# Three spans of tokens instead of two in a one-layer language tower, with batch 0 projected head by head

## The chip, the cores and the metric

The kernel runs on one core of a Trainium2 chip as a single launch. The metric is the device time of that launch in microseconds. Before the change it took 641.9 us (median of three runs, 639.36 to 642.07).

## The reference, cut to what matters

The input is 8 batches of 512 token ids. One layer: a token embedding that is multiplied by one of 100 matrices of 64x64, chosen by the token's rule; layernorm; attention with 8 heads of rank 32 over 512 tokens; layernorm; a gate that picks 2 of 8 experts of width 128.

```python
# x: (8, 512) ids; D = 64, 100 rules, H = 8 heads, R = 32, 8 experts of 128
h = einsum('bsd,bsde->bse', base[x], rule_transform[token_rules[x]])
n = layernorm(h)
q = einsum('btd,hrd->bhtr', n, Q); k = einsum('bud,hrd->bhur', n, K)
attn = softmax(einsum('bhtr,bhur->bhtu', q, k) / sqrt(D))
h = h + einsum('bhtd,hde->bte', einsum('bhtu,bud->bhtd', attn, n), VO)
n = layernorm(h)
w = softmax of the top 2 of (n @ Wg + bg + bias), zero elsewhere
y = einsum('teh,ehd->ted', relu(einsum('td,edh->teh', n, W1) + b1), W2) + b2
h = h + einsum('ted,te->td', y, w)
```

## The kernel before, in words

**Tokens by rule.** The 4096 tokens are sorted by rule so that TensorE can multiply 64 of them at a time by one 64x64 matrix. That is done in two spans: batches 0 and 1 (8 chunks of 128 tokens), and batches 2 to 7 (24 chunks). For each span GpSimd's queue (POOL) fetches table rows by id (`fetch`, one indirect DMA per chunk), VectorE (DVE) works out the position of each token (`look`, `starts`, `slots`, which ends with `pos_ok`; `tile_rules`), POOL scatters the rows to DRAM in sorted order (`place`, one indirect DMA per chunk), the sorted rows are loaded two groups at a time (`load_pair`), TensorE (PE) transposes a group of 512 rows and multiplies it (`turn`, `apply`; in the later order the items `rT` and `rule`), the result goes to DRAM (`store_group`), and POOL gathers it back in token order (`bring`, one indirect DMA per chunk of a batch, which ends with `y_loaded`). The first span has 15 groups, the second 19.

**Attention.** Per batch: `layernorm`, `xT` (transpose, split in a high and a low part), `proj` (four products of 512 columns for queries and keys, each copied by ScalarE (ACT) as the high part and subtracted by DVE as the low part), `stack` (24 DMAs that put high, low and high rows of each head under each other, 96 rows), score tiles (96x128 by 512, 32 per batch) of which DVE takes the maximum of each row (L849), the negated maxima turned to a row (`mt`, `negm`) and sent by DMA as row 97 (`max_row`), the transposed scores again with that row (`st`, L1041), exp on ACT, and the product with the values (PV, L1069), `vo` and then the experts (`xT2`, `gate`, `up`, `down`, `back`).

**The order.** Everything after the first span runs in steps (b, k) with b from -2 to 8 and 16 steps k to a batch. In step 16b+k PE does two `st` tiles for the next step, one or two score tiles, the PV products of batch b, and then the items that `aux_at(b, k)` lists, written to two PSUM banks in turn (`ring`): an item waits until the one two places before it was drained. `s_units` says which score tiles stand in a step: tile pair j in step j - 12, so they run 12 steps ahead of `st`. `N_AT` says in which step DVE starts a layernorm, `R_AT` where the second span's groups stand (up to three a step from step (0, 0)). Below a step of batch 0 is called by its k, and step 16 is the first of batch 1. All engines are in order: a waiting instruction holds up everything behind it on its engine.

The maximum of a score tile frees one of two banks, so PE can be at most two score tiles ahead of DVE:

```python
if n >= 2:
    pe.wait_ge(S["mx_done"], n - 1)
```

Loads and stores of the first span's groups are issued by SyncE's queue (SP), those of the second by POOL. SP also issues the stacks and the rows of maxima; for batch 0 ACT issues the keys' half of the stack (L552). In SP's loop the row of maxima of the first heads of the next batch stands behind two stacks of the batch after it: `stack(b + 2, 0)`, `stack(b + 2, 1)`, `max_row(b + 1, 0)`.

## Time and profile before

| | us |
|---|---|
| time, median of 3 runs | 641.9 |
| the profiled execution's own time | 639.52 |
| its span, first to last instruction | 637.7 |
| PE, DVE, ACT, POOL busy in the span | 516.8, 410.2, 285.8, 240.7 |
| first exp of batch 0's attention | about 121 |
| first PV product of batch 0, 1, 2, 3 | 125.7, 207.3, 257.6, 307.7 |
| batches 3, 4, 5, 6, from one first PV to the next | about 54.2 each |

A row of the timeline gives the start of a run of instructions and how long it lasts; the span is split into the fill (until batch 0's first PV product), the batches, and a tail. `PEclk` is the granted TensorE clock: 1.00 is 2.4 GHz and 0.50 is 1.2 GHz.

### The profile page before, as it was taken

How to read it: one execution, taken by the hardware profiler on the slowest of the kernel's cores; microseconds unless marked ns; L12 is line 12 of the kernel's file. 1: busy time of each engine (PE TensorE's matmuls, PEld its weight loads, DVE VectorE, ACT ScalarE, POOL GpSimd, SP SyncE). 2: the span in 40 equal slices, each digit the busy share in tenths (PEclk: the TensorE clock that was granted, in tenths of full speed). 3: DMA queues.
4: the chain of work that ended last, by engine and by line, in shares of the span. 5: the costliest groups of instructions: out<-in, count | busy, mean ns of one | idle time of the engine just before them, and what ended most of it. 6: DMA issues, size and time to landing. Idle time of an engine off the chain costs nothing.

```text
span 637.7 us, 9098 instructions
## 1 busy us (share of the span) xinstructions
PE 516.8 (81%) x2604; PEld 273.5 (43%) x2604; DVE 410.2 (64%) x970; ACT 285.8 (45%) x548; POOL 240.7 (38%) x395
## 2 busy tenths in 40 slices
PE   0179235988798969999999999999998999979490
PEld 0048212555444325455445445444543544446240
DVE  5636867732149748898689598778667747356530
ACT  0114010265555444655555546555654565642250
POOL 5775376432257303113322241331323225228414
PEclk9999855598999979999999999999998999997876
DMA  8736209333921624314204404220440000000000
GB/s 242 289 92 160 55 27 205 100 99 79 233 42 27 162 51 112 88 43 96 63 2 100 109 2 92 68 51 10 92 109 1 2 11 9 2 1 10 0 9 8
DMA packets 21774, 47.03 MB, mean 74 GB/s; under 512 B 6240, under 2 KB 11552, under 8 KB 21664
## 3 DMA queue, kind: packets, MB, share of 16 engines
q1 hardware_dynamic: 15392, 32.23, 21.0%
q0 software_dynamic: 4752, 8.20, 5.3%
q10 hardware_dynamic: 1584, 6.03, 2.9%
q8 instruction: 24, 0.39, 0.3%
q14 instruction: 22, 0.18, 0.1%
HBM read 9.97 MB, written 11.01 MB: 33 GB/s over the span
## 4 chain that ended last, share of the span: by engine, by line
PE 61%; DVE 16%; POOL 6%; issue 6%; DMA 4%; ACT 3%; SPq 2%; ACTq 0%; POOLq 0%; DVEq 0%
PE bank L1069 16%; PE bank L1057 11%; PE bank L1041 8%; PE bank L942 5%; PE bank L1027 5%; PE bank L1008 4%; DVE mx L849 4%; POOL ctxT L434 3%; PE bank L1002 2%; PE bank L1003 2%; DVE r_sb L867 2%; DMA ks<-qk_l 2%; POOL r_sb L503 2%; PE bank L933 1%; DVE ln_s L769 1%
## 5 line engine op out<-in xcount | busy, mean ns | idle before, releaser
L849 DVE TENSOR_REDUCE mx<-bank 128x1 f32<-128x512 f32 x256 | 170.8, 688 | 88.6 <-PE bank L1057 85.6
L503 POOL TENSOR_TENSOR r_sb<-r_sb 128x256 f32<-128x256 f32 (+2 forms) x192 | 99.7, 519 | 288.0 <-DVE r_sb L884 187.9
L560 ACT ACTIVATE prob<-bank 128x512 f32<-128x512 f32 x256 | 138.6, 596 | 52.5 <-PE bank L1041 52.1
L1069 PE MATMUL bank<-prob,xa 128*64 128x512 f32 x512 | 139.9, 625 | 0.0
L1057 PE MATMUL bank<-ks,qs 96*128 96x512 f32 x256 | 121.9, 484 | 12.6 <-DVE mx L849 11.4
L1057 PEld LDWEIGHTS bank<-ks,qs 96*128 96x128 f32 x256 | 50.7, 199 | 129.6 <-issue 107.6
L1041 PE MATMUL bank<-qs,ks 97*128 97x512 f32 x256 | 88.6, 427 | 0.7 <-DMA qs<-negm 0.4
L600 ACT ACTIVATE r_sb<-bank,stay 128x512 f32<-128x512 f32 x64 | 43.2, 687 | 67.6 <-PE bank L1003 67.4
L1041 PEld LDWEIGHTS bank<-qs,ks 97*128 97x128 f32 x256 | 43.5, 192 | 19.2 <-issue 13.0
L1069 PEld LDWEIGHTS bank<-prob,xa 128*64 128x64 f32 x512 | 25.5, 136 | 44.5 <-issue 41.5
L942 PE MATMUL bank<-r_sb,eT 128*64 128x64 f32 (+1 forms) x544 | 40.6, 231 | 2.8 <-ACT y_out L580 1.8
L450 POOL DMA_INDIRECT hbuf<-y_sorted,pos x32 | 30.8, 961 | 25.3 <-DMA y_sorted<-y_out 16.2
L942 PEld LDWEIGHTS bank<-r_sb,eT 128*64 128x64 f32 x544 | 35.9, 143 | 9.6 <-issue 4.0
L434 POOL DMA_INDIRECT ctxT<-in_table,ids x32 | 33.6, 1049 | 13.8 <-issue 9.4
L1027 PEld LDWEIGHTS bank<-stay,ctxT 128*128 128x128 f32 x256 | 33.6, 196 | 6.4 <-issue 2.4
L442 POOL DMA_INDIRECT emb_sorted<-ctxT,pos x32 | 32.6, 1018 | 9.9 <-issue 9.4
L1027 PE MATMUL bank<-stay,ctxT 128*128 128x128 f32 x256 | 35.3, 282 | 0.2 <-DVE r_sb L884 0.2
L884 DVE TENSOR_TENSOR r_sb<-bank,rsum 128x512 f32<-128x512 f32 x32 | 22.1, 690 | 20.2 <-PE bank L1027 20.0
L1008 PE MATMUL bank<-r_sb,stay 128*64 128x512 f32 x128 | 32.1, 610 | 2.3 <-ACT r_sb L600 2.2
L1002 PE MATMUL bank<-xs,w_h 128*128 128x512 f32 x64 | 31.0, 484 | 1.0 <-DVE r_sb L884 0.7
L606 ACT CAST qk_h<-bank 128x512 fp32r<-128x512 f32 x32 | 18.4, 588 | 29.8 <-PE bank L993 23.1
L872 DVE TENSOR_TENSOR qk_l<-bank,qk_h 128x512 fp32r<-128x512 f32 x32 | 21.7, 687 | 15.3 <-ACT qk_h L606 15.3
(137 smaller groups left out, 601.2 us busy)
## 6 DMA issues: line engine op xcount, KB each, us to landing
qs<-qk_h SPq DMA_DIRECT2D x64, 128.0 KB, 2.4
ks<-qk_h SPq DMA_DIRECT2D x56, 128.0 KB, 2.4
qs<-qk_l SPq DMA_DIRECT2D x32, 128.0 KB, 2.5
ks<-qk_l SPq DMA_DIRECT2D x28, 128.0 KB, 2.6
emb_sorted<-front ACTq DMA_DIRECT2D x4, 608.0 KB, 10.7
y_sorted<-y_out POOLq DMA_DIRECT2D x19, 128.0 KB, 2.6
e_in<-emb_sorted POOLq DMA_DIRECT2D x9, 256.0 KB, 3.3
emb_sorted<-front ACTq DMA_DIRECT2D x3, 640.0 KB, 9.3
```

The source lines that it names most:

```text
L434: nc.gpsimd.indirect_dma_start(etok[:, c, :], None, table, bass.IndirectOffsetOnAxis(ap=ids[:, 1, c:c + 1], axis=0)).then_inc(e_got[c // Q ...
L503: nc.gpsimd.tensor_tensor(a[:, at:at + width], src[:, 0:width], src[:, width:2 * width], ALU.add).then_inc(S["pool_chain"], 1)
L560: nc.scalar.activation(prob[:, step % NPROB, u % 2, :], bank[u % NST][:], ACT.Exp, scale=SC).then_inc(S["exp_done"], 1)
L600: nc.scalar.activation(hid[:, i, :], ring(a)[:], ACT.Relu, bias=b1_f[:, i:i + 1]).then_inc(S["relu_done"], 1)
L849: V.tensor_reduce(mx[:, u // 16, u % 16:u % 16 + 1], bank[3 + n % 2][:], AX.X, ALU.max).then_inc(S["mx_done"], 1)
L942: last = M(out_[0:TS, s * D:(s + 1) * D], eT[:, g % 2, col:col + TS], r_sb[:, at_:at_ + D] if isinstance(at_, int) else r_sb[:, bass.ds(at ...
L1002: M(out_[:], w1_h[:, i * HID:(i + 1) * HID], xs[:, 1, :], start=True, stop=False)
L1008: last = M(out_[64 * t:64 * t + 64, :], w2_f[:, 2 * i + t, :], hid[:, 2 * i + t, :], start=True, stop=True)
L1027: last = M(out_[:, pair * 128:(pair + 1) * 128], ctxT[:, b % 2, pair, i * 128:(i + 1) * 128], vo_blk[:, pair, :, :].rearrange("p t e -> p ...
L1041: M(bank[u % NST][:], ks[:, ub % 2, h, ut * 128:(ut + 1) * 128], qs[:, ub % 2, h, :], start=True, stop=True).then_inc(S["st_ps"], 1)
L1057: M(bank[3 + n % 2][:], qs[0:96, nb % 2, h, tt * 128:(tt + 1) * 128], ks[0:96, nb % 2, h, :], start=True, stop=True).then_inc(S["s_ps"], 1)
L1069: last = M(bank[5][64 * hh:64 * hh + 64, :], xa[:, b % XAR, ut, :], prob[:, (16 * b + k) % NPROB, hh, :], start=(ut == 0), stop=(ut == J - 1))
```

## The change

There are three spans of tokens: batch 0 alone (4 chunks, 14 groups), batches 1 and 2 (8 chunks, 15 groups) and batches 3 to 7 (20 chunks, 18 groups). That is 47 groups instead of 34. The 15 groups of the second span stand eight before step (-2, 0)'s other work and seven in steps -6 to -1; the 18 of the third stand two a step from step 11 on (`RULE_AT`). Batch 0's queries and keys are made head by head (`head`): two products per item with weights that are laid out three times side by side, so that the 96 stacked rows come out of PE directly and no stack DMA is needed; ACT copies 96 rows, DVE corrects 32. Its row maxima go out in four quarters of two heads (`mq`, `quarter_row`) instead of two halves. Score tile pairs stand two a step (`pair_at`) for batch 0 from step -5 and for batch 1 from step 8 to 11. The counts, starts and slots of the third span stand in steps -3 to 4. Batch 1's keys are stacked by SP like all others. The projections of batches 1, 2 and 3 move to steps 5 to 7, 12 to 14 and 28 to 30 ((1, 12) to (1, 14)), before they were in steps 2 and 3, 14 and 15, and 21 to 24.

```diff
-    FIRST = 2 * J
-    SPAN = ((0, FIRST), (FIRST, NC))
+    SPAN = ((0, J), (J, 3 * J), (3 * J, NC))
+    QUARTER = ((0, J), (J, 3 * J), (3 * J, 5 * J), (5 * J, 7 * J), (7 * J, NC))
+    OF = (0, 1, 2, 2, 2)
     NG = [-(-(NR + ((hi - lo) * 128 - 1) // TS) // GT) for lo, hi in SPAN]
-    BASE = (0, NG[0])
-    TOTAL = NG[0] + NG[1]
+    BASE = (0, NG[0], NG[0] + NG[1])
+    TOTAL = sum(NG)
     PAIRS = [[g] if g + 1 == end else [g, g + 1] for base, n in zip(BASE, NG) for end in (base + n,)
              for g in range(base, base + n, 2)]
-    NP0 = -(-NG[0] // 2)
+    NP = (0, -(-NG[0] // 2), -(-NG[0] // 2) - (-NG[1] // 2))
...
+        RULE_AT = {1: [-32] * 8 + [-6, -5, -4, -3, -2, -2, -1, -1],
+                   2: [11 + g // 2 for g in range(NG[2] + 1)]}
+        HEAD_AT = [-6, -6, -5, -4, -2, -1, 0, 1]
+        QROW_AT = [-3, -1, 1, 4]
+
+        def pair_at(j):
+
+            if j < 8:
+                return -5 + j // 2
+            return max(j - LEAD, (j - 8) // 2 - 1 if j < 16 else 8 + (j - 16) // 2)
...
-            return {1: (0, 2), 2: (0, 13)}.get(nb, (nb - 2, XT))
+            return {0: (-2, 4), 1: (0, 5), 2: (0, 12), 3: (1, 11)}.get(nb, (nb - 2, XT))
 
         def proj_at(nb):
 
-            return {1: ((0, 2), (0, 2), (0, 3), (0, 3)), 2: ((0, 14), (0, 14), (0, 15), (0, 15))}.get(
-                nb, [(nb - 2, k) for k in PROJ])
+            return {0: (), 1: ((0, 5), (0, 6), (0, 6), (0, 7)), 2: ((0, 12), (0, 13), (0, 13), (0, 14)),
+                    3: ((1, 12), (1, 13), (1, 13), (1, 14))}.get(nb, [(nb - 2, k) for k in PROJ])
...
+            todo += [("head", 0, 2 * h + t) for h in range(H) if HEAD_AT[h] == at_ for t in range(2)]
+            todo += [("mq", 0, q) for q in range(4) if QROW_AT[q] == at_]
+            todo += [("count", 2, t) for t in range(2) if at_ == 0]
+            todo += [("row", 2, 0)] if at_ == 5 else []
+            for i, steps in RULE_AT.items():
+                for g in range(NG[i] + 1):
+                    if steps[g] == at_:
+                        todo += [("rT", BASE[i] + g, 0)] if g < NG[i] else []
+                        todo += [("rule", BASE[i] + g - 1, 0)] if g else []
...
+            return [divmod(2 * j + t, 32) for j in range(16 * B) if pair_at(j) == 16 * b + k for t in range(2)]
...
+            late = BASE[1] + 11
...
+            def quarter_row(q):
+
+                sp.wait_ge(S["negq_ready"], q + 1)
+                sp.dma_start(qs[96:97, 0, 2 * q:2 * q + 2, :].rearrange("o h (t n) -> o (h t) n", n=128).bitcast(F32),
+                             negq[:, q, :].bitcast(F32)).then_inc(S["mq_in"], 16)
+                sp.wait_ge(S["mq_in"], 16 * (q + 1))
...
+            quarter_row(0)
+            for g in range(late, BASE[2]):
+                sp.wait_ge(S["y_ok"], g + 1)
+                store_group(sp, g)
+                if g == late + 1:
+                    quarter_row(1)
+            quarter_row(2)
+            quarter_row(3)
+            sp.wait_ge(S["trow_ok"], 3)
+            sp.wait_ge(S["zeroed_2"], 16 * 6)
+            ones_row(1)
+            for g in range(4):
+                stack(1, g)
...
-            fetch(range(FIRST + 10))
-            pool.wait_ge(S["zeroed_0"], 16 * 3)
-            place(0, range(FIRST))
-            fetch(range(FIRST + 10, NC))
+            fetch(range(16))
+            pool.wait_ge(S["zeroed_0"], 16 * 4)
+            place(0)
+            fetch(range(16, 20))
+            pool.wait_ge(S["zeroed_1"], 16 * 4)
+            place(1)
+            fetch(range(20, 26))
             nc.gpsimd.memset(xa[:], 1.0).then_inc(S["xa_set"], 1)
             pool.wait_ge(S["xa_set"], 1)
             for g in range(NG[0] - 4, NG[0]):
                 store_sent(pool, g)
             bring(0, 0)
-            pool.wait_ge(S["zeroed_1"], 16 * 4)
-            place(1, range(FIRST, FIRST + 2 * QC))
+            fetch(range(26, NC))
             values(0)
-            place(1, range(FIRST + 2 * QC, NC))
-            pool.wait_ge(S["scattered_1"], 16 * (NC - FIRST))
-            for n in range(NP0, len(PAIRS) + AHEAD):
+            for g in range(BASE[2] - 4, BASE[2]):
+                store_sent(pool, g)
+            bring(1, 1)
+            pool.wait_ge(S["zeroed_2"], 16 * 6)
+            place(2)
+            bring(1, 2)
+            values(1)
+            pool.wait_ge(S["scattered_2"], 16 * (NC - 3 * J))
+            for n in range(NP[2], len(PAIRS) + AHEAD):
                 if n < len(PAIRS):
-                    if n >= NE_IN // 2:
-                        pool.wait_ge(S["eT_ps"], PAIRS[n - NE_IN // 2][-1] + 1)
+                    pool.wait_ge(S["eT_ps"], PAIRS[n - NE_IN // 2][-1] + 1)
                     load_pair(pool, n)
-                if n == NP0 + 2:
-                    bring(0, 1)
-                for g in PAIRS[n - AHEAD] if n >= NP0 + AHEAD else ():
+                for g in PAIRS[n - AHEAD] if n >= NP[2] + AHEAD else ():
                     pool.wait_ge(S["y_ok"], g + 1)
                     store_group(pool, g)
-                if n == NP0 + 6:
-                    values(1)
+                if n == NP[2] + 5:
+                    values(2)
             for g in range(TOTAL - 4, TOTAL):
                 store_sent(pool, g)
-            for b in range(2, B):
-                bring(1, b)
+            bring(2, 3)
...
+                        if kind == "head":
+                            act.wait_ge(S["hd_ps"], i + 1)
+                            stacked = ks if i % 2 else qs
+                            nc.scalar.copy(stacked[0:96, 0, i // 2, :], ring(a)[0:96, :]).then_inc(S["hd_hi"], 1)
...
+            later = chain(low_parts(), look(2, 2), look(2, 3), look(2, 4))
             for g in range(NG[0]):
                 dve.wait_ge(S["y_ps"], g + 1)
                 store_sent(dve, g - 4)
                 V.tensor_copy(y_out[:, g % 4, :], bank[2 + g % 2][0:TS, :]).then_inc(S["y_ok"], 1)
-                if 5 <= g < 9 or g >= 11:
-                    next(later, None)
-            run(later)
-            starts(1)
-            slots(1, 1)
-            slots(1, 2)
+                if g == 2:
+                    keep_row(1, bank[5])
+                if g < 5 or g in (6, 8, 10, 12):
+                    next(later)
+            for _ in range(4):
+                next(later)
+            for _ in range(4):
+                next(later)
...
+            N_AT = {1: (0, 2), 2: (0, 8), 3: (1, 7), 4: (1, 12)}
+            SPAN2_AT = {-3: 2, -2: 2, 1: 1, 2: 1, 3: 2, 4: 2}
...
+                        if kind == "head":
+                            dve.wait_ge(S["hd_hi"], i + 1)
+                            low = ks[64:96, 0, i // 2, :] if i % 2 else qs[32:64, 0, i // 2, :]
+                            V.tensor_tensor(low, ring(a)[64:96, :] if i % 2 else ring(a)[32:64, :],
+                                            low.bitcast(F32), ALU.subtract).then_inc(S["hd_lo"], 1)
...
+                if kind == "head":
+                    pe.wait_ge(S["xs_ready"], 1)
+                    h = i // 2
+                    o = 4 * (2 * (i % 2) + h % 2) + h // 2
+                    M(out_[0:96, :], wd_h[:, o].rearrange("p r n -> p (r n)"), xs[:, 0, :], start=True, stop=False)
+                    last = M(out_[0:96, :], wd_l[:, o].rearrange("p r n -> p (r n)"), xs[:, 0, :], start=False, stop=True)
+                    last.then_inc(S["hd_ps"], 1)
```

GpSimd's queue from the first scatter on, before (`y_out0_1` or `zeroed_1` name a span by their first digit; `x7` is seven more):

```order
L442 DMA emb_sorted<-ctxT,pos 7680x64 [waits pos_ok,zeroed_0]
L442 DMA emb_sorted<-ctxT,pos 7680x64 x2
L445 MEMSET mark 1x1
L442 DMA emb_sorted<-ctxT,pos 7680x64 x5
L434 DMA ctxT<-in_table,ids 128x68 x14
L464 MEMSET xa 128x768
L450 DMA hbuf<-y_sorted,pos 128x64 [waits y_out0_1,y_out0_0,y_out0_2,y_out0_3,xa_set]
L450 DMA hbuf<-y_sorted,pos 128x64 x3
L442 DMA emb_sorted<-ctxT,pos 9728x64 [waits pos_ok,zeroed_1]
L442 DMA emb_sorted<-ctxT,pos 9728x64 x7
```

And the same queue now, from batch 0's gather to the load of the third span's first groups:

```order
L507 DMA hbuf<-y_sorted,pos 128x64 [waits y_out0_0,y_out0_3,y_out0_1,y_out0_2,xa_set]
L507 DMA hbuf<-y_sorted,pos 128x64 x3
L492 DMA ctxT<-in_table,ids 128x68 x6
L515 COPY xa<-xn 128x4x63 [waits xn_ready]
L507 DMA hbuf<-y_sorted,pos 128x64 [waits y_out1_3,y_out1_0,y_out1_2,y_out1_1]
L507 DMA hbuf<-y_sorted,pos 128x64 x3
L499 DMA emb_sorted<-ctxT,pos 9216x64 [waits pos_ok,zeroed_2]
L499 DMA emb_sorted<-ctxT,pos 9216x64 x19
L507 DMA hbuf<-y_sorted,pos 128x64 x4
L515 COPY xa<-xn 128x4x63 [waits xn_ready]
L364 DMA e_in<-emb_sorted 128x2x256 [waits eT_ps,scattered_2]
```

Six fetches moved behind batch 0's gather, and batch 2's gather (the four behind the nineteen) now stands behind all twenty scatters of the third span.

VectorE now, between the last result copy of the first span and batch 0's layernorm, which begins with the read of `hbuf` (`e_got3` is counted up by the fetches of chunks 20 to 27):

```order
L835 COPY y_out<-bank 64x512 [waits y_out0_1,y_ps,dve_chain]
L729 CAST rule<-ctxT 128x8 [waits e_got3]
L702 TENSOR_SCALAR rule<-rule 128x8 [waits dve_chain]
L703 TENSOR_TENSOR rule<-rule 128x8 [waits dve_chain]
L704 TENSOR_SCALAR rule<-rule 128x8 [waits dve_chain]
L732 TENSOR_TENSOR oh<-cst,rule 128x800 [waits dve_chain]
L737 TENSOR_TENSOR same<-rule 128x8x16 [waits oh_ok]
L739 TENSOR_TENSOR same<-same,cst 128x8x8 [waits dve_chain]
L741 TENSOR_REDUCE rank<-same 128x8 [waits dve_chain]
L742 CAST rule_i<-rule 128x8 [waits dve_chain]
L852 TENSOR_REDUCE ln_s<-hbuf 128x4 [waits y_loaded0,dve_chain]
```

Before, the counts of the second span and the slots of chunks 8 to 23 stood there, and all fetches had been issued.

VectorE again, at step 8 before, where batch 2's layernorm meets the row maxima of batch 1 (`mx`):

```order
L849 TENSOR_REDUCE mx<-bank 128x1 [waits mt_ps,s_ps]
L849 TENSOR_REDUCE mx<-bank 128x1 [waits s_ps] x11
L753 TENSOR_REDUCE ln_s<-hbuf 128x4 [waits y_loaded2]
L754 TENSOR_SCALAR ln_s<-ln_s 128x4 [waits dve_chain]
L756 TENSOR_TENSOR ln_c<-hbuf,ln_s 128x256 [waits dve_chain]
```

And now:

```order
L994 TENSOR_TENSOR qk_l<-bank,qk_h 128x512 [waits qk_hi] x3
L852 TENSOR_REDUCE ln_s<-hbuf 128x4 [waits y_loaded2]
L853 TENSOR_SCALAR ln_s<-ln_s 128x4 [waits dve_chain]
L855 TENSOR_TENSOR ln_c<-hbuf,ln_s 128x256 [waits dve_chain]
L958 TENSOR_REDUCE mx<-bank 128x1 [waits mq_ps,s_ps,dve_chain]
L958 TENSOR_REDUCE mx<-bank 128x1 [waits s_ps] x3
```

All 32 row maxima of batch 1 now stand behind this layernorm.

TensorE at steps 30 and 31 of the changed kernel: the last projection of batch 3 (`xs,wqk`), a `vo` item (`stay,ctxT`), and the first `st` tiles of batch 2 (`qs,ks`), which wait for the row of maxima (`m_in`):

```order
L1137 MATMUL bank<-xs,wqk_h 128x512 [waits xs_ready,negm_ready]
L1138 MATMUL bank<-xs,wqk_l 128x512
L1172 MATMUL bank<-stay,ctxT 128x128 [waits ctx_copied,vo_used]
L1172 MATMUL bank<-stay,ctxT 128x128 x3
L1191 MATMUL bank<-qs,ks 128x512 [waits exp_done,m_in] x2
```

Before, that last projection stood six steps earlier, in step 24.

## Rows read from the trace of the kernel before

**Rows 1.** Busy time by stage: stretch, length, engines (x instructions), clock, DMA.

```profile
41.00:73.90 32.90, 24.42 (x320) 20.33 (x318) 18.77 (x43) 11.03 (x30) 15.29 (x15) 1.00 0.53 137
73.90:120.30 46.40, 21.37 (x40) 9.63 (x40) 33.97 (x88) 3.51 (x7) 33.03 (x36) 0.50 0.45 107
120.30:184.30 64.00, 54.13 (x426) 35.51 (x426) 19.91 (x41) 37.71 (x84) 18.67 (x29) 0.94 0.47 117
184.30:257.60 73.30, 64.18 (x258) 29.54 (x257) 54.47 (x118) 35.10 (x68) 30.88 (x41) 0.95 0.37 86
...
307.70:361.90 54.20, 52.84 (x241) 26.48 (x240) 44.11 (x103) 30.75 (x58) 15.67 (x33) 1.00 0.27 62
```

**Rows 2.** GpSimd's groups by line: names, count | busy, mean ns | idle before.

```profile
L442 POOL DMA_INDIRECT emb_sorted<-ctxT,pos x32 | 32.6, 1018 | 9.9 <-issue 9.4 <-DVE pos L701 0.5
L450 POOL DMA_INDIRECT hbuf<-y_sorted,pos x32 | 30.8, 961 | 25.3 <-DMA y_sorted<-y_out 16.2 <-issue 9.1
```

**Rows 3.** Timeline of the fill: start, length, instruction, idle time before.

```profile
29.20 1.00 POOL L442 DMA_INDIRECT emb_sorted<-ctxT,pos  x1 [0.30 <-issue]
...
43.72 0.55 PE L933 MATMUL bank<-cst,e_in 128*128 128x128 f32 x3 [2.39 <-DMA e_in<-emb_sorted]
...
50.77 1.15 PE L942 MATMUL bank<-r_sb,eT 128*64 128x64 f32 x16
...
52.21 1.15 PE L942 MATMUL bank<-r_sb,eT 128*64 128x64 f32 x16
...
69.07 0.68 DVE L736 COPY y_out<-bank 64x512 f32<-64x512 f32 x1
...
72.99 0.95 POOL L450 DMA_INDIRECT hbuf<-y_sorted,pos  x1 [13.68 <-DMA y_sorted<-y_out]
...
80.81 0.42 DVE L753 TENSOR_REDUCE ln_s<-hbuf 128x4 f32<-128x256 f32 x1
...
86.32 1.09 PE L988 MATMUL bank<-cst,xn 128*128 128x128 f32 x4 [17.34 <-DVE xn L778]
...
88.81 0.80 PE L992 MATMUL bank<-xs,wqk_h 128*128 128x512 f32 x1 [1.41 <-DVE xs L855]
...
118.14 0.27 ACT L611 ACTIVATE negm<-bank 16x128 fp32r<-16x128 f32 x1 [24.01 <-PE bank L1018]
...
120.26 1.22 PE L1041 MATMUL bank<-qs,ks 97*128 97x512 f32 x2 [0.30 <-DVE mx L849]
```

**Rows 4.** VectorE's groups by line and form.

```profile
L849 DVE TENSOR_REDUCE mx<-bank 128x1 f32<-128x512 f32 x256 | 170.8, 688 | 88.6 <-PE bank L1057 85.6 <-DVE ln_s L771 0.3
...
L872 DVE TENSOR_TENSOR qk_l<-bank,qk_h 128x512 fp32r<-128x512 f32 x32 | 21.7, 687 | 15.3 <-ACT qk_h L606 15.3
...
L688 DVE TENSOR_TENSOR sel<-oh,cnt 128x800 f32<-128x800 bf16 x4 | 4.0, 989 | 0.1
```

**Rows 5.** Timeline at steps 3, 8, 9 and 10.

```profile
150.83 1.15 PE L942 MATMUL bank<-r_sb,eT 128*64 128x64 f32 x16 [0.30 <-ACT y_out L580]
...
184.27 1.08 PE L1069 MATMUL bank<-prob,xa 128*64 128x512 f32 x4
...
186.42 1.08 PE L1069 MATMUL bank<-prob,xa 128*64 128x512 f32 x4
...
189.50 0.42 DVE L753 TENSOR_REDUCE ln_s<-hbuf 128x4 f32<-128x256 f32 x1 [0.85 <-DMA hbuf<-y_sorted,pos]
```

**Rows 6.** Timeline of the stall in batch 1, and SyncE's queue ahead of it.

```profile
224.77 1.23 SPq L388 DMA_DIRECT2D ks<-qk_h  x2
...
228.56 0.59 ACT L606 CAST qk_h<-bank 128x512 fp32r<-128x512 f32 x1 [6.68 <-DMA ks<-qk_l]
```

**Rows 7.** First PV product of batch 2.

```profile
257.58 1.08 PE L1069 MATMUL bank<-prob,xa 128*64 128x512 f32 x4
```

**Rows 8.** DMA issues: queue, count, KB each, median us to landing.

```profile
qs<-qk_l SPq DMA_DIRECT2D x32, 128.0 KB, 2.5
...
hbuf<-y_sorted,pos POOLq DMA_INDIRECT x32, 2.4
```

More of the change, by code:

```diff
@@ L243, in aux_at @@
                 todo.append(("down", b - 3, 3))
[L244 removed]
+            if k == MT[1] and 1 <= b < B:
                 todo.append(("mt", b, 1))
@@ L727, in _ @@
-            for hh in range(2):
-                r = slice(64 * hh, 64 * hh + 64)
-                V.tensor_tensor(vo_blk[r, :, hh, :], vo_blk[r, :, hh, :], vo_row0[r, :, :], ALU.subtract).then_inc(S["w_ok"], 1)
-            V.tensor_scalar(gi[:], ramp_f[:, 0:NE], 1000.0, None, ALU.add).then_inc(S["w_ok"], 1)
-            later = chain(look(1, 2), look(1, 3))
+            for i in range(2):
+                run(look(i, i))
+                starts(i, bank[4], bank[5])
+                run(slots(i))
+                tile_rules(i)
+                if i == 0:
+                    keep_row(0, bank[5])
@@ L827, in _ @@
                 for k in range(16):
-                    if (b, k) == (-2, 9):
-                        slots(1, 3)
-                        tile_rules(1)
+                    if 16 * b + k in SPAN2_AT:
+                        for _ in range(SPAN2_AT[16 * b + k]):
+                            next(later, None)
                     if k == 0 and 0 <= b - 2 < B - 2:
@@ L979, in aux @@
                 drained(pe, a)
+                if kind == "head":
+                    pe.wait_ge(S["xs_ready"], 1)
[4 more added lines that the diff above has]
+                    last.then_inc(S["hd_ps"], 1)
+                if kind == "mq":
+                    pe.wait_ge(S["mx_done"], 8 * (i + 1))
+                    nc.tensor.transpose(out_[0:2 * J, 0:128], mx[:, i // 2, i % 2 * 2 * J:(i % 2 + 1) * 2 * J], ident).then_inc(S["mq_ps"], 1)
+                if kind == "count":
+                    pe.wait_ge(S["oh_ok"], len(QUARTER))
+                    for c in range(NC - 3 * J):
+                        last = M(out_[:, 0:NR], ones_bf[:] if i else before[:], oh[:, c, :], start=c == 0, stop=c == NC - 3 * J - 1)
+                    if i:
+                        last.then_inc(S["ranked"], 1)
+                if kind == "row":
+                    rule_row(2, out_)
                 if kind == "rT":
```

344 lines of the change are left out of this document (200 added, 144 removed).

## The prediction

> **What bounds the kernel now.** I read the stages first [rows 1]. From batch 3 on, TensorE is busy 52.84 of 54.20 us at full clock: there the kernel is bound by TensorE, and the change adds nothing to those steps. Up to batch 2 it is not. From 41.0 to 257.6 us TensorE is busy 24.4 + 21.4 + 54.1 + 64.2 = 164.1 of 216.6 us, so 52.5 us are idle, the largest piece between 73.9 and 120.3, where it works 21.4 of 46.4 us at half clock. The window before it shows why: groups keep TensorE busy until 69 us, then it idles 17.34 us for batch 0's layernorm (`L988`) [rows 3].
>
> The fill is a chain [rows 3]: the first scatter at 29.20 us; the first group at 43.72; the last result copied at 69.07 + 0.68; the first row gathered at 72.99; layernorm from 80.81; the transpose at 86.32; projections at 88.81; first `st` at 120.26. The first PV product (end of the fill) is at 125.7 by the table. From there batch 0's steps 0 to 7 take 58.6 us, because the second span's groups stand in them, and step 8 starts at 184.27 [rows 5]. Batch 2's first PV is at 257.58 [rows 7]; this is the last point at which I expect a difference, since behind it both orders are the same steps at TensorE's pace.
>
> **The fill.** A gather costs POOL 0.96 + 0.30 of issue = 1.26 us and a scatter 1.02 + 0.30 = 1.32 [rows 2]; I use the gather's 1.26 for a fetch. Sixteen fetches instead of 18 go ahead of the first scatter: it starts at 29.20 - 2.5 = 26.7. Four scatters instead of eight end at 32.0. Before, the first group began 3.9 us behind the last scatter (43.72 against 29.20 + 8 x 1.32 = 39.8), which would give 36; the ten warm-up products behind POOL's `mark` may hold it to 38. I take 37.7, 6 us earlier. A group costs 52.21 - 50.77 = 1.44 us; before, with counts between them, 15 groups and the last copy took 26.0 us. Fourteen at about 1.5 and the pipe's 1.7 give 60.4. The store and its landing took 72.99 - 69.75 = 3.2: batch 0's gather starts at 63.6 and ends at 68.7.
>
> This would let layernorm start at 71 (before 80.81, right behind VectorE's slots). But VectorE stands in front of it at the `look` of chunks 20 to 27, and fetches 26 and 27 are now behind the gather: they end at 71.2 and, if they land in 2.4 us as a gather does [rows 8], are there at 73.6. The `look` has one operation like the 0.99 us ones over 128x800 and smaller ones, 3.3 us in all, so layernorm starts at 76.9. Its 5.5 us (86.32 - 80.81) and the 2.5 to the first projection give 82.4 and 84.9: 3.9 us earlier than before. Without the wait it would be about 79. The second span's first 8 groups fill TensorE until about 75; then it idles some 7 us, and I expect its clock to fall as it did before [rows 1, 3].
>
> **From the first projection to the first PV.** Before: 88.81 to 120.26 is 31.5 us, with stack DMAs, 16 tiles, their maxima and a row of maxima. Now no stack, whose transfers took 0.6 us of queue each and 2.5 to land [rows 6, 8]. Instead each of the steps -6 to -1 is a chain: two head items (queries and keys), for each ACT's copy and VectorE's subtraction (0.69 for 512 columns) [rows 4], a group or two of the second span, two to four score tiles and their maxima at 0.69 each. A ring item waits for the one two before it. By the pieces a step takes 6.0 us at full clock and 8.2 at half. `st` for step 0 stands in step -1, five steps on: at 6.6 us a step first `st` is at 118 (before 120.26), bounds 115 and 126; the first PV, with the rest of step -1, at 128 (before 125.7). What batch 0 gains in front it gives to the seven groups and heads that now stand ahead of its exps.
>
> The Trainium skill ("TensorE: Matmul & The Clock Gate", section "Part 1: The HAM clock gate (the "warmup" mystery)") says that an idle TensorE is gated to half and that sustained work opens it again. The first half is what the rows show (half clock behind the 17.34 us of idling). On the second, the trace speaks against a quick return: with 21.4 us of work in 46.4 the clock stayed at 0.50. If it came back during the heads, the first PV would be at about 122.
>
> **Steps 0 to 7: when the third span's positions are known.** VectorE has, between 84.9 and `pos_ok` of the third span, 32 maxima (22.0 us), 16 subtractions of up to 0.69 (11.0), batch 1's layernorm (5.5), and counts and slots for 20 chunks: two operations of 0.99 for each 8 chunks and some 30 small ones, about 11. That is 50 us with no wait: not before 131 to 135. With the waits of the head chain and the slots handed out as far as step 4, I take 154, at most 158.
>
> Behind `pos_ok` POOL issues twenty scatters (20 x 1.32 = 26.4) and only then batch 2's gather (4 x 1.26 = 5.0), which lands 2.4 later: 154 + 33.8 = 187.8 [rows 2]. VectorE waits for it at step 8, where batch 2's layernorm stands ahead of all row maxima of batch 1; TensorE can be two score tiles ahead of VectorE, so it stands too. Before, this same wait was 0.85 us [rows 5]: the gather came when it was needed. So step 8 starts at about 188 (before 184.27), although seven groups fewer and no counts stand in the steps before it. In the cover that is gone lies the price: TensorE's work between 128 and 188 is about 35 us.
>
> The Trainium skill's "Perfetto Trace Analysis", section "DMA Instruction — SWDGE (GPSIMD)", says that such an instruction's end is the end of descriptor generation, not of the transfer. The trace agrees: a gather's instruction takes 0.96 us and its rows land 2.4 us after the issue [rows 2, 8]; by the instruction's end alone the sums would come out some 1.5 to 2.4 us earlier.
>
> **Step 8 to batch 2's first PV.** Before 73.3 us, 64.2 of them busy [rows 1]. Added: 18 groups at 1.44 (TensorE alone) to 1.8 (through the ring, where 0.30 of the wait for the copy is to be seen at step 3 [rows 5]), 26 to 32 us; eight score tiles of batch 1 that before stood ahead of step 8, 8 x 0.5 = 4, and beside them 4 maxima a step in steps 8 to 11, 2.8 us of VectorE in steps that took 2.15 [rows 5]; layernorm pieces beside them make these steps about 4.1. The third span's last results (step 20) are stored, land (3.2) and are gathered for batch 3 (5.0 + 2.4) before its layernorm at step 23: a wait of 0 to 5 us, I take 4. Its projections come at steps 28 to 30. Before, two stacks of batch 3 in SyncE's queue stood ahead of batch 2's first row of maxima too, but four or five steps earlier than `st` needed it; now the last projection is in step 30 and `st` in step 31. The row of maxima then comes 12 DMAs (7.2 us at 0.6), 0.6 and 1.8 to land, and 2.0 for copy and subtraction behind it, less 1.5 of a step: a stall of about 10. Before, this stretch had a stall of 6.68 us in front of batch 2's casts, for the stacks [rows 6], and some of that goes. Sum: 73.3 - 7 + 29 + 4 + 3 + 4 + 10 = 116. Lower end: TensorE's 64.2 + 26 + 4 and one short stall, 98; upper 120.
>
> Then batch 2's first PV is at 188 + 116 = 304; part of the 18 groups will overlap waits, and I take 300 against 257.6: + 42.4. Ends: 178 + 95 = 273 with a fast VectorE (+ 15) and 192 + 120 = 312 (+ 54), the tail of steady batches unchanged.
>
> **Total.** Profiled execution 639.5 + 42.4 = 681.9. The median of the runs shown is 2.4 above the profiled time; half of that changes nothing here, and I say 682.
>
> **Rivals.**
> Front faster than I think: VectorE runs through the heads without waits, `pos_ok` at 140. The gather lands at 174, step 8 at 175 to 178, and the rest as above: 639.5 + 42.4 - 14 = 668. For it: maxima and subtractions alone give 131 to 135. Against: the clock is at half there and each head is a serial chain.
>
> The other side, faster than before: the 13 added groups cost 13 x 1.44 = 18.7 us of TensorE, the heads some 5, and between 41 and 257.6 it idled 52.5 us. If the groups fall in these holes, and batch 0's exps start when layernorm does (10 us earlier), the time falls to about 639.5 - 10 = 630. It decides on batch 2's gather: it has to have landed by about 155, so `pos_ok` by 122. VectorE's 50 us from 84.9 exclude that unless the subtractions and slots are far cheaper than their nearest rows.
>
> The clock stays at half through the heads and again behind the stall at step 8: steps -6 to 0 at 8.2 instead of 6.6, and some 10 us of products at half speed later: + 12, 694. For it: the 0.50 of the whole window; against: 0.94 and 0.95 in the next two.
>
> That the change doesn't do what it says: batch 0's exps are not earlier, since the `look` waits for fetches behind the gather and the heads have to share their steps with groups. That is part of my forecast; were it wrong, 5 us would come back: 677.
>
> **Chances.** My forecast and its neighbours 677 to 694: 0.65 (own range 670 to 698). The front rival, 655 to 670: 0.20. Small losses, 643 to 655: 0.04. Within 0.5% (about 3 us, what a measurement of this kernel can tell from no change): 0.03. Faster: 0.08. The range for 8 in 10 is 652 to 704: the low end takes in most of the front rival, the high end the clock and both stalls at their upper bounds. Slower by over 0.5% sums to 0.89.
>
> **What would show it.** First transposes at 37 to 38; batch 0's layernorm waiting for `ctxT` (the `look`), not for `hbuf`; first `st` at 115 to 126; `pos_ok` at 140 to 158, and right behind it 24 POOL DMAs; a VectorE wait for `hbuf` at step 8 of over 10 us, with TensorE idle behind it; a wait of the first `st` of batch 2 for the row of maxima (`negm`) of about 10 us; batches 3 to 6 at 54.2 each. The forecast is wrong if batch 2's gather lands before step 8 is reached, or if the groups in steps 11 to 20 cost less than 1.4 us apiece.

## The result, and the profile after

The changed kernel takes 709.5 us (median of 10 runs, 706.1 to 723.8) against 641.9 before: ratio 1.105, 95% interval 1.101 to 1.109. The forecast was slower, 682 us, range 652 to 704. The direction and the places were right, the size was not: 67.6 us were lost where 40 were forecast. The profiled execution took 713.1 us with a span of 711.3, 3.6 us above the median; its span is 73.6 us longer than that of before. Ratios are made of undisturbed runs alone, so a median can stand a little off its ratio. Where a comparison of two profiles is made below, it is with these 73.6; the forecast on this basis was 42.4.

The stages of the changed kernel, cut at the first PV product of batch 0, at its step 8, at the first PV of batches 1, 2, 3 and 4 (start and end, length, then busy time and count of PE, PEld, DVE, ACT, POOL, then clock, DMA share, GB/s):

```profile
73.90:131.50 57.60, 37.10 (x238) 24.62 (x236) 30.89 (x69) 22.27 (x48) 6.43 (x7) 0.82 0.18 42
131.50:179.30 47.80, 31.49 (x127) 13.41 (x126) 27.89 (x68) 15.46 (x30) 20.10 (x21) 0.77 0.15 39
179.30:243.80 64.50, 46.28 (x250) 25.28 (x249) 23.73 (x47) 23.75 (x52) 18.40 (x26) 0.75 0.39 101
243.80:326.90 83.10, 63.71 (x339) 34.85 (x338) 37.83 (x78) 33.81 (x70) 26.32 (x40) 0.84 0.32 81
326.90:380.80 53.90, 53.12 (x221) 25.81 (x220) 40.39 (x96) 29.55 (x56) 11.13 (x20) 0.93 0.27 62
380.80:435.00 54.20, 52.83 (x239) 26.43 (x238) 44.70 (x103) 30.66 (x58) 19.53 (x37) 1.00 0.28 64
```

Against [rows 1]: the first PV is 5.8 us later (131.5 against 125.7); the way to step 8 is 10.8 shorter (47.8 against 58.6); from step 8 to batch 2's first PV it is 147.6 against 73.3, 74.3 more; batch 2 takes 53.9 instead of 50.1 (its first PV was at 257.58 [rows 7]); from batch 3 on both kernels need 54.2. So the loss is in one stretch, with the clock at 0.75 and 0.84.

The fill, from the timeline (start, length, engine, line, in brackets the idle time before it and what ended that):

```profile
57.74 3.38 SPq L369 DMA_DIRECT2D y_sorted<-y_out  x2
...
63.45 1.51 ACT L638 COPY eT<-bank 64x256 f32<-64x256 f32 x4 [7.36 <-issue]
...
68.52 0.96 POOL L507 DMA_INDIRECT hbuf<-y_sorted,pos  x1 [9.68 <-DMA y_sorted<-y_out]
...
77.57 0.17 DVE L729 CAST rule<-ctxT 128x8 f32<-128x8 int32 x1 [19.28 <-DMA ctxT<-in_table,ids]
...
80.53 0.42 DVE L852 TENSOR_REDUCE ln_s<-hbuf 128x4 f32<-128x256 f32 x1
...
85.69 1.11 PE L1133 MATMUL bank<-cst,xn 128*128 128x128 f32 x4 [7.88 <-DVE xn L877]
...
88.30 0.71 PE L1111 MATMUL bank<-xs,wide 128*96 128x512 f32 x1 [1.49 <-DVE xs L977]
...
120.27 1.05 PE L1191 MATMUL bank<-qs,ks 97*128 97x512 f32 x2
```

Beside [rows 3]: the last results are stored 11 us earlier than before, yet layernorm starts at 80.53, before at 80.81. VectorE stands 19.28 us in front of `ctxT`, that is, of fetches 26 and 27 behind the gather. And the gather starts 10.2 us behind the last result's copy (57.61 + 0.68 to 68.52), not 3.2. The zeroing of the third span's rows (six DMAs that ScalarE issues, behind which its own copy waits 7.36) runs beside those stores; e5_clear_late tests whether it is the cause. The first `st` comes at 120.27, before at 120.26.

The place where it stops, at step 8, and the other two waits behind it:

```profile
157.20 0.18 DVE L785 TENSOR_TENSOR pos<-slot_i 128x20 int32<-128x20 int32 x1
...
158.16 0.99 POOL L499 DMA_INDIRECT emb_sorted<-ctxT,pos  x1 [19.90 <-DVE pos L785]
...
187.45 0.95 POOL L507 DMA_INDIRECT hbuf<-y_sorted,pos  x1 [0.30 <-issue]
...
190.40 0.42 DVE L852 TENSOR_REDUCE ln_s<-hbuf 128x4 f32<-128x256 f32 x1 [17.93 <-DMA hbuf<-y_sorted,pos]
...
192.36 1.36 PE L1208 MATMUL bank<-ks,qs 96*128 96x512 f32 x2 [10.38 <-DVE mx L958]
...
281.04 0.76 PE L1208 MATMUL bank<-ks,qs 96*128 96x512 f32 x1 [4.64 <-DVE mx L958]
...
321.44 1.22 PE L1191 MATMUL bank<-qs,ks 97*128 97x512 f32 x2 [11.30 <-DMA qs<-negm]
```

The positions are known at 157; twenty scatters and four gathers end at 188.4; layernorm 2 has waited 17.93 us where it waited 0.85 before [rows 5]; TensorE, two score tiles ahead, 10.38. TensorE's waits from step 8's eve to batch 1 show one more, that of batch 1's first score tile for its stack (`ks<-qk_l`), just ahead of the other (columns: total, times, longest):

```profile
PE bank L1208 <- DVE mx L958: 11.5, 4, 10.4
PE bank L1208 <- DMA ks<-qk_l: 7.0, 1, 7.0
```

While TensorE stood there its clock fell, and it stayed down after the work came back. The 16 us behind the wait:

```profile
192.00:208.00 16.00, 14.74 (x30) 5.77 (x30) 11.35 (x28) 3.25 (x6) 0.00 (x0) 0.50 0.10 37
```

14.74 us busy in 16.00, all at half clock. TensorE's clock rows put the half clock from 174.2 to 208.3.

### The profile page after: what moved, and what is told of

Read it like the earlier page. It is cut to its first block, busy times and chain, and to the rows that moved or that the text cites. A ratio compares the mean times of both kernels' runs of the same rounds, so it can differ in the third digit from the quotient of the medians.

```text
span 711.3 us, 9743 instructions
## 1 busy us (share of the span) xinstructions
PE 564.8 (79%) x2866; PEld 302.9 (43%) x2866; DVE 422.4 (59%) x991; ACT 311.0 (44%) x603; POOL 240.1 (34%) x393
## 4 chain that ended last, share of the span: by engine, by line
PE 61%; DVE 15%; POOL 8%; issue 6%; DMA 5%; ACT 3%; SPq 1%; POOLq 0%; DVEq 0%; ACTq 0%
PE bank L1219 15%; PE bank L1208 11%; PE bank L1191 8%; PE bank L1065 7%; PE bank L1172 4%; PE bank L1153 4%; DVE mx L958 4%; POOL emb_sorted L499 3%; PE bank L1147 2%; PE bank L1148 2%; POOL ctxT L492 2%; DVE r_sb L989 2%; POOL r_sb L564 1%; DMA y_sorted<-y_out 1%; POOL hbuf L507 1%
## 5 line engine op out<-in xcount | busy, mean ns | idle before, releaser
L1219 PE MATMUL bank<-prob,xa 128*64 128x512 f32 x512 | 150.2, 667 | 0.0
L1191 PE MATMUL bank<-qs,ks 97*128 97x512 f32 x256 | 93.6, 449 | 11.7 <-DMA qs<-negm 11.7
L672 ACT ACTIVATE r_sb<-bank,stay 128x512 f32<-128x512 f32 x64 | 43.0, 686 | 67.7 <-PE bank L1148 67.6
L1065 PE MATMUL bank<-r_sb,eT 128*64 128x64 f32 (+1 forms) x752 | 58.8, 237 | 12.8 <-ACT eT L638 6.0
L1065 PEld LDWEIGHTS bank<-r_sb,eT 128*64 128x64 f32 x752 | 52.2, 149 | 22.5 <-ACT eT L638 6.5
L1191 PEld LDWEIGHTS bank<-qs,ks 97*128 97x128 f32 x256 | 46.4, 205 | 31.1 <-issue 13.4
L507 POOL DMA_INDIRECT hbuf<-y_sorted,pos x32 | 30.7, 961 | 68.0 <-DMA y_sorted<-y_out 59.6
L1172 PEld LDWEIGHTS bank<-stay,ctxT 128*128 128x128 f32 x256 | 35.2, 204 | 6.8 <-issue 2.4
L1172 PE MATMUL bank<-stay,ctxT 128*128 128x128 f32 x256 | 37.1, 291 | 0.5 <-DVE qk_l L994 0.3
L1006 DVE TENSOR_TENSOR r_sb<-bank,rsum 128x512 f32<-128x512 f32 x32 | 22.1, 689 | 22.4 <-PE bank L1172 22.4
L1153 PE MATMUL bank<-r_sb,stay 128*64 128x512 f32 x128 | 32.1, 610 | 2.4 <-ACT r_sb L672 2.4
L369 POOL DMA_DIRECT2D y_sorted<-y_out x18 | 11.0, 609 | 63.6 <-ACT y_out L643 63.4
L638 ACT COPY eT<-bank 64x256 f32<-64x256 f32 x66 | 24.2, 367 | 17.8 <-PE bank L1056 9.8
```

The source lines that it names most:

```text
L1065: last = M(out_[0:TS, s * D:(s + 1) * D], eT[:, g % 2, col:col + TS], r_sb[:, at_:at_ + D] if isinstance(at_, int) else r_sb[:, bass.ds(at ...
L1153: last = M(out_[64 * t:64 * t + 64, :], w2_f[:, 2 * i + t, :], hid[:, 2 * i + t, :], start=True, stop=True)
L1172: last = M(out_[:, pair * 128:(pair + 1) * 128], ctxT[:, (b + 1) % 2, pair, i * 128:(i + 1) * 128], vo_blk[:, pair, :, :].rearrange("p t e ...
L1191: M(bank[u % NST][:], ks[:, ub % 2, h, ut * 128:(ut + 1) * 128], qs[:, ub % 2, h, :], start=True, stop=True).then_inc(S["st_ps"], 1)
L1219: last = M(bank[5][64 * hh:64 * hh + 64, :], xa[:, b % XAR, ut, :], prob[:, (16 * b + k) % NPROB, hh, :], start=(ut == 0), stop=(ut == J - 1))
```

## The experiments

Each has its median over the timed rounds and the ratio to the kernel before on the same chip; what it gained is read from the ratio. The changed kernel stands at 1.1048 [1.1009, 1.1087]; 0.01 of ratio is 6.4 us. Of e1_gather_first and e3_row_first only stretches behind step 8 are read, since their profiled executions had the heads at a lower clock (0.61 and 0.60 from 73.9 us to the first PV, the changed kernel's 0.82).

A stage is read from one profiled execution, so its spread counts. From step 8 to batch 1, with the same instructions, it is 64.5 us in the changed kernel, 60.8 in e2_fetch_first, 62.4 in e3_row_first and 62.5 in e5_clear_late. Batch 1, from first PV to first PV, takes 79.9 to 83.1 us in the five executions that leave it as it is. Gains in a stage are set against these.

**e1_gather_first.**

```
             bring(1, 1)
+            bring(1, 2)
             pool.wait_ge(S["zeroed_2"], 16 * 6)
             place(2)
-            bring(1, 2)
```

> Only change to the new kernel: batch 2's gather (four DMAs) stands ahead of the third span's twenty scatters on GpSimd's queue instead of behind them. My theory (the wait of batch 2's layernorm at step 8 is the gather's, and costs 10.4 us of TensorE and then half clock): the gather lands at about 145, the layernorm waits for nothing, TensorE keeps only the 7.0 us wait for batch 1's stack, the clock is back to full sooner; the scatters end 5 us later, which groups at step 11 do not feel. Time 709.5 - 10 to - 16, so 694 to 700. Rival A (the cost is the groups' and the half clock's alone, the wait only moves to the next gate, the scattered rows of the third span at step 11): first PV of batch 2 within 3 us of 326.9, time 706 to 710.

698.2 us, ratio 1.0875 [1.0816, 1.0933]: 11.1 us less, its interval apart from that of the changed kernel. Step 8 takes 5.5 us instead of 15.6, and layernorm 2 finds its rows. VectorE and the stretch from step 8 to batch 1:

```profile
180.99 0.41 DVE L852 TENSOR_REDUCE ln_s<-hbuf 128x4 f32<-128x256 f32 x1
...
187.80:239.90 52.10, 43.72 (x250) 24.30 (x249) 22.72 (x44) 23.75 (x52) 14.51 (x22) 0.84 0.49 122
```

No brackets behind the layernorm: no wait. 52.1 us where the changed kernel has 64.5, 12.4 less, and 8.7 less than the shortest with the wait (60.8). The stack's wait (6.8 us) stays. Rival A falls: the groups at step 11 did not notice that the scatters ended later.

**e2_fetch_first.**

```
-            fetch(range(20, 26))
+            fetch(range(20, 28))
 ...
-            fetch(range(26, NC))
+            fetch(range(28, NC))
```

> Only change: fetches 26 and 27 stand ahead of batch 0's gather. Theory: VectorE's look of chunks 20 to 27 (19.3 us of waiting, until 77.57) no longer stands ahead of batch 0's layernorm, which starts when the gather has landed, at 75 to 76 instead of 80.5; the 4.7 us travel through the chain of heads to the positions of the third span and to the gather behind the scatters: time 704 to 706. Rival (the chain between 88 and 157 is paced by the groups that start at 58 and by TensorE): time 708 to 710.

702.0 us, ratio 1.0947 [1.0888, 1.1007]: 6.5 less, the two intervals just apart. But the trace does not carry all of it: layernorm 0 starts at 77.80, now waiting for its own gather,

```profile
77.80 0.42 DVE L852 TENSOR_REDUCE ln_s<-hbuf 128x4 f32<-128x256 f32 x1 [8.58 <-DMA hbuf<-y_sorted,pos]
```

2.7 us earlier, not 4.7; the first `st` moved by 0.9, layernorm 2 by 1.1, batch 1's first PV by 3.5. Another 5.4 us came in batches 1 and 2, whose waits are the same; there the half clock behind the wait for the row of maxima lasted 10.2 us instead of 20.5. That the `look` stood in the way of layernorm 0 is shown. What it cost the kernel is not: e4_busy_wait, whose fill is that of the changed kernel, has the first PV at 130.6 and layernorm 2 at 188.9, this kernel at 130.6 and 189.3. So behind the heads the traces show no gain beyond their spread, and the 6.5 us of the ratio rest on two intervals that only just part.

**e3_row_first.**

```
+                if b == 1:
+                    max_row(2, 0)
                 if 0 <= b + 2 < B:
                     stack(b + 2, 0)
                     stack(b + 2, 1)
-                if 1 <= b and b + 1 < B:
+                if 2 <= b and b + 1 < B:
                     max_row(b + 1, 0)
```

> Only change: SyncE sends batch 2's first row of maxima ahead of the first two stacks of batch 3 instead of behind them. Theory: the wait of 11.3 us of the first st of batch 2 goes entirely, and with it the half clock of 314 to 335 us: 11.3 plus some 4: time 693 to 699. Rival (the row is late for another reason, or the stack becomes late and the score tiles of batch 3 wait instead): the wait moves behind, time 705 to 710.

698.9 us, ratio 1.0854 [1.0768, 1.0940]: 12.4 less. SyncE's queue now:

```profile
307.84 0.52 SPq L436 DMA_DIRECT2D qs<-negm  x1
314.45 0.53 SPq L427 DMA_DIRECT2D qs<-qk_h  x1
```

and step 30 takes 3.5 us instead of 15.8, batch 1 70.1 instead of 83.1 (79.9 at the least where the wait stands). A part is given back: batch 2 takes 54.0 where e2_fetch_first has 50.7, with its steps 6 and 7 at 4.9 and 4.6 us instead of 3.1 and 3.0, because the cast of batch 4's projections waits until batch 3's last stack has been read. In e6_all_four the same wait reads so:

```profile
310.08 0.59 ACT L681 CAST qk_h<-bank 128x512 fp32r<-128x512 f32 x1 [3.44 <-DMA ks<-qk_l]
```

**e4_busy_wait.** In `score_tile`, for batch 1's tiles 0 and 2:

```
+                            free = 2 * (16 * b + k + 2)
+                            pe.wait_ge(S["exp_done"], free - NST + 1)
+                            for _ in range(12 if u == 0 else 19):
+                                M(bank[free % NST][:, 0:384], ident, cst[:, 0:384], start=True, stop=True)
```

> Only change: while TensorE waits at step 8 for batch 1's stack and then for the row maximum held up by batch 2's layernorm, it runs 12 and 19 products of 384 columns (their results are overwritten), about 5.8 and 9.2 us at full clock. All waits stay. Theory (the half clock from 174.2 to 208.3 costs steps 8 to 12 TensorE time): the clock stays at 1.0 there, steps 9 to 11 take about 4.3 instead of 5.6 us, time 4 to 8 us shorter, 702 to 706. Rival (these steps are paced by VectorE's four row maxima of 0.69 and the layernorm, the clock costs nothing): 708 to 711.

Ratio 1.0904 [1.0828, 1.0981], 9.2 less; its runs reach from 698.3 (the profiled one) to 714.4 with their median at 705.7, so the size of the gain is loose. From step 8 to batch 1:

```profile
177.70:237.00 59.30, 49.79 (x288) 28.84 (x287) 23.45 (x47) 23.70 (x52) 18.35 (x26) 1.00 0.41 108
```

59.3 us instead of 64.5, at full clock throughout, with the wait for the gather as long as before (VectorE's longest is 18.1). Steps 9 to 11 take 3.9, 4.5 and 5.5 us instead of 5.6, 5.6 and 6.6. The 19 products took 12.4 us, not the 9.2 expected, and so filled that wait to its end. Half clock behind the wait cost 5.2 us against the changed kernel's profile, and 1.5 to 3.2 against the other three executions of this stretch (clock 0.79 to 0.82). The rival, that the clock costs nothing, falls; whether it is the 4 to 8 us expected stays open, the stage gives 1.5 to 5.2.

**e5_clear_late.** `clear(2)` moved from ahead of ScalarE's step loop to its second step.

> Only change: the zeroing of the third span's sorted rows (six DMAs that ScalarE issues) stands after the second span's first eight groups instead of ahead of them. In the new kernel ScalarE's copy for the first of these groups waits 7.4 us behind these issues, and batch 0's last results, issued at 57.7, are gathered only from 68.5 on, 9.7 us of waiting of GpSimd. Theory: the stores then land in about 3 us, batch 0's gather starts at 61 to 64 instead of 68.5, the fetches behind it and the look follow, batch 0's layernorm starts at 73 to 76 instead of 80.5, all until the gather at step 8 is 4 to 7 us earlier: time 702 to 706. Rival (the chain of heads takes it up, as it took most of the 2.7 us in e2_fetch_first, where the first st moved by 0.9 us): 707 to 710.

706.1 us, ratio 1.1011 [1.0942, 1.1080]: 2.4 less, not told apart from none. The mechanism is there: the gather of batch 0 starts at 62.69 after 3.99 us of waiting instead of at 68.52 after 9.68, and the first PV is at 125.4 instead of 131.5, earlier than in any of the four executions with the old fill (130.6 to 140.3). But the runs, 696.3 to 711.6, scatter more than the gain. Inconclusive as a time, clear as a step of the fill.

**e6_all_four.** The edits of e1, e2, e3 and e5 in one kernel.

> The four edits together: batch 2's gather ahead of the third span's scatters, fetches 26 and 27 ahead of batch 0's gather, batch 2's first row of maxima ahead of batch 3's stacks, the zeroing later. Theory (the waits are separate and their prices add): 709.5 less 11.5, 6.8, 12.8 and 5, about 673, range 668 to 680; what is left over the kernel before, some 30 us, is the 13 more groups, the head items and half clock. Rival (they share one slack, a removed wait uncovers the next one: the third span's scatters at step 11): 685 to 695.

677.9 us, ratio 1.0547 [1.0463, 1.0632]: 32.1 less, where the four alone give 11.1 + 6.5 + 12.4 + 2.4 = 32.4. The prices add, as far as intervals of 2.5 to 5.5 us to either side can tell. The stretch from step 8 to batch 2 still takes 121.8 us, 48.5 more than before:

```profile
171.40:225.90 54.50, 46.20 (x252) 25.22 (x251) 22.79 (x44) 23.82 (x52) 14.45 (x22) 0.79 0.47 117
225.90:293.20 67.30, 58.19 (x339) 31.41 (x338) 37.06 (x77) 34.16 (x70) 23.19 (x37) 0.95 0.26 70
```

40.2 of these 48.5 are busy time of TensorE (104.4 against 64.2 [rows 1]), a part of it work at half clock.

**e7_thin_groups.**

```
-                for s in range(GT):
+                for s in range(1 if g >= BASE[2] else GT):
```

> As e6_all_four, but each of the 18 groups of the third span does one of its eight 64x64 products; transposes, copies, loads and stores stay. This kernel leaves out seven eighths of the third span's rule products, for its time alone. Theory (the groups cost TensorE's own time, 1.15 us of products apiece): 18 x 7/8 x 1.15 = 18 us at most, 12 to 18 less than e6_all_four. Rival (a group's cost is its chain of copies and ring waits): less than 8 us.

672.9 us, ratio 1.0450 [1.0396, 1.0503]: 6.2 less than e6_all_four, with overlapping intervals. By its words the rival (under 8 us) won. The steps of batch 1 with groups show why: steps 16 to 18 of this kernel and, below them, steps 16 to 19 of e6_all_four,

```profile
224.90:243.00 18.10, 14.41 (x51) 6.66 (x52) 4.21 (x7) 11.46 (x27) 5.12 (x9) 0.72 0.78 200
```

```profile
225.90:248.00 22.10, 20.60 (x179) 13.32 (x178) 5.53 (x8) 14.92 (x34) 5.57 (x9) 1.00 0.58 163
```

With less work TensorE's clock fell (0.72 in these steps, half from 233.0 to 256.9), with it the steps grew from 4.3 to 7.2 us: steps 16 to 19 together take 25.1 us, and 22.1 with all products. The profile is that of the slowest of its five runs (679.4), so it shows what can happen, not what each run lost. A kernel that leaves work out is no price list for it.

**e8_double_groups.** The same line, each product twice: `for s in [s for s in range(GT) for _ in range(2 if g >= BASE[2] else 1)]`.

> As e6_all_four, but each product of the 18 groups of the third span is made twice into the same place (1.15 us of TensorE more per group, nothing else). Theory (a group costs TensorE its own time, and e7_thin_groups fell short of its 12 to 18 us only because a less busy TensorE was clocked down between 233 and 257 us): 14 to 21 us more than e6_all_four, about 695. Rival (the steps with groups are paced by the copies of ScalarE and the two ring banks, products lie in that shade): under 8 us more.

692.7 us, ratio 1.0810 [1.0771, 1.0848]: 16.9 more than e6_all_four, intervals apart, for 18 x 1.15 = 20.7 us of products. A step of batch 1 with two groups takes 7.3 instead of 5.4 us, at full clock (27.85 busy of 29.20):

```profile
230.80:260.00 29.20, 27.85 (x305) 20.68 (x304) 5.53 (x8) 14.43 (x34) 5.57 (x9) 1.00 0.37 96
```

So a group's products lie on the path by about 0.8 of their length (16.9 of 20.7); the theory stands, e7's rival falls.

**e9_busy_fill.** As e6_all_four, with eight such overwritten products ahead of batch 0's transpose and e4's twelve at the stack.

> As e6_all_four, but TensorE runs 8 products of 384 columns (overwritten afterwards) while it waits for batch 0's layernorm, and 12 while it waits for batch 1's stack. No wait is taken away. Theory (half clock behind these two idle pieces costs time): the half clock at 74 and from 166 to 190 us is gone, 4 to 7 us less than e6_all_four, 670 to 674, and its runs lie closer together. Rival (the clock falls elsewhere instead, or VectorE paces steps 8 to 11): within 2 us of e6_all_four.

670.4 us, ratio 1.0502 [1.0436, 1.0567], the shortest median with three spans. By the ratio that is 2.9 us less than e6_all_four, between the 4 to 7 of the theory and the 2 of the rival, and the intervals overlap: the time does not settle it. The profile shows the mechanism. From 73 us to the first PV, and from step 8's eve to batch 1,

```profile
73.00:119.70 46.70, 34.10 (x212) 21.42 (x210) 26.62 (x56) 19.16 (x41) 1.03 (x2) 0.96 0.27 84
167.00:215.90 48.90, 38.97 (x252) 22.02 (x251) 22.53 (x44) 23.70 (x52) 14.31 (x21) 0.97 0.51 129
```

the clock is at 0.96 and 0.97, the first PV comes at 119.7 instead of 123.7, and the second stretch is 5.6 us shorter. Executions with the same instructions as e6_all_four up to there spread as well: first PV at 121.5 in e8_double_groups and 125.9 in e7_thin_groups, second stretch 51.6 in e10_double_early. So the two places gained 1.8 to 6.2 and 2.7 to 5.6 us. "Closer together" did not come: its runs reach from 668.0 to 677.5.

**e10_double_early.** As e6_all_four, the products of the seven groups in steps -6 to -1 twice.

> As e6_all_four, but the products of the seven groups of the second span that stand among batch 0's head items (steps -6 to -1) are made twice, 7 x 1.15 = 8.1 us more of TensorE. It tells whether these added groups lie on the path of the fill. Theory, as the prediction had it (each step there is a serial chain of TensorE, ScalarE and VectorE, a group in it costs its own time): first PV product and end 6 to 9 us later, 684 to 687. Rival (TensorE idles there for VectorE, the groups lie in its shade): under 3 us, 676 to 681.

682.5 us, ratio 1.0635 [1.0549, 1.0721]: 5.6 more, intervals overlapping. In the trace the heads start at 79.8 instead of 80.4, the first `st` at 117.9 instead of 112.4, the first PV at 130.5 instead of 123.7: 6.8 us for 8.1 of products. From the first head to the first PV it takes 50.7 us at a clock of 0.83, against 43.3 in e6_all_four (0.83) and 43.0 in e8_double_groups (0.84), which has the same instructions there. At the place itself the groups are on the path; at the end the expected 6 to 9 was missed narrowly and not settled.

## Why the prediction was right and wrong

*The fill: right in kind.* The first groups (transposes at 36.4, forecast 37.7), the `look` in front of layernorm 0 and the idle TensorE came much as written. Layernorm 0 was forecast at 76.9 and came at 80.5: the term "the store and its landing took 3.2" measured 10.2, since the zeroing runs beside it (e5_clear_late gives 5.8 of it back). First `st` forecast 118, measured 120.3; first PV 128, measured 131.5. The way from the first head to the first PV took 43.2 us where 43.1 were forecast; that was partly luck, since the same instructions took 50.3 in the profiles of e1_gather_first and e3_row_first. That groups lie on the path here is supported by e10_double_early.

*The clock in the heads: not as weighed.* The trace of before spoke "against a quick return", and the sum took steps at 6.6 us between full and half clock. At the first heads the half clock lasted from 82.1 to 92.3, and it came back for 6.8 us at 116 and 3.4 at 126; the stretch had 0.82. In the profile of e4_busy_wait, which is the same kernel up to there, it lasted 17.1 us (80.4 to 97.5) with the first PV at 130.6; in those of e1_gather_first and e3_row_first, also the same up to there, 37.5 us, with the first PV at 140.3 and 138.1. So the first half of the clock rival did happen in two of four profiled executions. How long it lasts differs from run to run, and nothing in the rows of before could have told it.

*Positions, scatters, gather: right.* `pos_ok` forecast 154, measured 157.2 (165.8 and 163.6 in the two profiles with the long half clock, beyond the "at most 158"), so the front rival with its 140 fell; the gather's rows forecast 187.8, used at 190.4. The wait it causes was forecast over 10 us and is 17.93; e1_gather_first shows that the gather's place behind the scatters makes it and that it is worth 11 us.

*Step 8 to batch 2's first PV: the step that failed.* The forecast had 116 us from 188; measured are 136.5 from 190.4 to 326.9:

```profile
190.40:326.90 136.50, 107.30 (x582) 59.56 (x582) 61.55 (x125) 57.56 (x121) 35.75 (x55) 0.83 0.31 79
```

The sum had 97 us of TensorE and 19 idle; it came to 107.3 and 29.2. Two terms failed. The first is the price of a stall: the forecast let it cost its own length, and put the half clock behind it into a rival with "+ 12". The clock was 0.83 in this stretch, and that is the 10 us of work. From step 8 to batch 2 the changed kernel and, below it, e9_busy_fill, where the waits for the gather and the row are gone and that for the stack is filled, run the same 588 products:

```profile
179.30:326.90 147.60, 109.99 (x588) 60.13 (x587) 61.56 (x125) 57.56 (x121) 44.72 (x66) 0.80 0.35 89
...
166.90:283.90 117.00, 97.83 (x588) 54.00 (x587) 59.59 (x122) 57.83 (x121) 37.69 (x59) 0.94 0.37 94
```

At a clock of 0.94 they are 97.8 us of work, about what the sum had, at 0.80 they are 110.0. In time this counts for less than in busy microseconds: e4_busy_wait won 1.5 to 5.2 us behind the wait of step 8, and the half clock came again behind the waits at steps 23 and 31. The second term is the idle time. Its two named waits were right (forecast 4 and 10, measured 4.6 and 11.3); what was missing is many small ones where groups, projections and layernorm pieces share a step (steps 12 to 14 take 25.8 us against 9.0 before). Besides, the sum took off 7 us for the stall of before. That was ScalarE's wait; TensorE's was 5.28, and it stood in front of batch 3's casts, not batch 2's:

```profile
229.92 0.59 PE L1022 MATMUL bank<-cst,srow 8*128 8x8 f32 x4 [5.28 <-DVE qk_l L872]
```

*The rest.* "I take 300" instead of the sum's 304 was a cut of 4 us with no row behind it, the low end of the range used 95 us for a stretch whose lower end had been worked out as 98, and batch 2 was taken as unchanged but is 3.8 us longer, at 0.93 clock. The account closes: 2.4 (188 to 190.4) + 20.5 + 4 + 3.8 = 30.7, against 73.6 - 42.4 = 31.2. The 7.0 us wait for batch 1's stack was not forecast at all; it lay in the shadow of the gather's wait and is a wait of its own in e1_gather_first.

*The rivals.* "Clock stays at half" was nearest, 694, and right in kind for the second place, though not large enough. Its "+ 12" was short by its own terms: seven steps at 8.2 instead of 6.6 us are 11.2, which leaves 1 for the products behind step 8. The faster side needed `pos_ok` by 122 and fell with it. Of what e6_all_four and e9_busy_fill leave, 30 to 36 us over before, the 13 more groups are by estimate about half: 13 x 1.44 = 18.7, of which 0.8 (e8_double_groups) to 0.9 (e10_double_early, 7.4 of 8.1) lies on the path, 15 to 17. The rest (head items in the fill, remaining half clock, the stack's wait) was not taken apart further and stays open; no run has the head items without the third span, or the third span without them.
